# Projection bias products on two halves of the TensorE array, and a new order of the work on every engine

### Which function is being tuned?

```python
y = depthwise_conv3x3(x, conv_w) + conv_b           # 64 channels
y = einsum('bhwc,vc->bhwv', y, proj_w) + proj_b     # 64 -> 256, the projection of this case
h = rmsnorm(gelu(y)) * norm_w
n = layernorm(h)                                    # attention
q, k, v = heads(n @ Wq + bq), heads(n @ Wk + bk), heads(n @ Wv + bv)
q, k = softmax(q, -1), softmax(k, -1)
context = einsum('bhnd,bhne->bhde', k, v)
a = q @ context / (q * k.sum(tokens)).sum(-1) + q
h = h + a @ Wo + bo
f = layernorm(gelu(layernorm(h) * g1 + b_1 @ ternary(w1).T + b1)) * g2 + b_2
out = h + f @ ternary(w2).T + b2
```

### Which lines change?

The four bias products of a projection use 64 rows of the array each instead of 128: image half `j` takes rows `64j` to `64j + 63`, and the two halves' products stand next to each other in the list, so that a product on the upper half follows one on the lower. For this the bias rows are prepared twice (on partitions 0 and 32, and on 64 and 96): ScalarE writes four bias columns instead of two, and VectorE scales all 128 partitions in one instruction and forms two low parts. The other part of the change is a new order of the calls in the lists of TensorE, VectorE, ScalarE and GpSimd, over the whole kernel; the work of the calls is the same. The core of the diff (the rest is of the same kind, calls moved by a few places):

```diff
                             mm(psP[j][:, u * D:(u + 1) * D], conv[part, a // 2 % 2, token:token + P], proj[part, :], start=(u == 0), stop=False,
                                skip_group_check=True)
                     pe.wait_ge(S["biases"], 1)
-                    for j in range(2):
-                        for u in range(2):
-                            ins = mm(psP[j][:, u * D:(u + 1) * D], unit_rows[:], proj_bias[:], start=False, stop=True, skip_group_check=True)
-                        ins.then_inc(S["proj_done"], 1)
+                    for u in range(2):
+                        for j in range(2):
+                            part = slice(j * C, (j + 1) * C)
+                            ins = mm(psP[j][:, u * D:(u + 1) * D], unit_rows[part, :], proj_bias[part, :], start=False, stop=True,
+                                     skip_group_check=True)
+                            if u == 1:
+                                ins.then_inc(S["proj_done"], 1)
...
                 convolve(1, 2)
-                conv_bias()
                 convolve(1, 3)
                 convolve(1, 4)
                 convolve(1, 5)
                 convolve(1, 6)
+                conv_bias()
                 convolve(1, 7)
                 convolve(1, 8)
                 spread_rows(0, "consts", 0)
                 convolve(2, 5)
+                convolve(2, 6)
                 project(0, "consts", 0, "consts", 0)
-                convolve(2, 6)
                 convolve(2, 7)
                 convolve(2, 8)
                 spread_rows(1, "consts", 0)
                 project(1, "ssq_done", 1, "ssq_done", 2)
                 convolve(3, 5)
+                convolve(3, 6)
                 project(2, "ssq_done", 3, "ssq_done", 4)
-                convolve(3, 6)
                 convolve(3, 7)
                 convolve(3, 8)
                 project(3, "ssq_done", 5, "ssq_done", 6)
@@ -542,51 +545,51 @@
                 project(4, "ssq_done", 7, "ssq_done", 8)
                 transpose_x(1, 0, "xTlo_done", 1)
...
                 transpose_q(0, 0, "mT_out", 1)
                 transpose_q(0, 1, "kv_ready", 1)
-                fold_b1(0, "tot_out", 1)
                 attend(0, 0, "shift_done", 19)
                 attend(0, 1, "shift_done", 20)
-                fold_b1(1, "ssq_done", 16)
+                fold_b1(0, "tot_out", 1)
                 attend(0, 2, "num_done", 1)
                 attend(0, 3, "num_done", 2)
                 logits(10, 0, "num_done", 3)
...
                 transpose_q(1, 1, "yT_out", 2)
-                transpose_q(2, 0, "qT_out", 3)
+                fold_b1(1, "ssq_done", 16)
                 attend(1, 0, "h2_done", 1)
                 attend(1, 1, "h2_done", 2)
+                transpose_q(2, 0, "qT_out", 3)
                 attend(1, 2, "num_done", 5)
                 attend(1, 3, "num_done", 6)
...
                 def bias_columns():
                     act.wait_ge(S["cols_in"], 16)
                     act.wait_ge(S["const_step"], 2)
-                    for part in (0, 32):
+                    for part in (0, 32, 64, 96):
                         ins = fn(bias_cols[0:C, part:part + 1], cols[0:C, CONVB:CONVB + 1], ACT.Copy)
                     ins.then_inc(S["bias_cols_done"], 1)
...
                 load_columns()
+                early_gelu()
                 diagonal(0)
                 diagonal(1)
                 diagonal(2)
-                bias_columns()
                 diagonal(3)
                 diagonal(4)
+                bias_columns()
                 diagonal(5)
                 diagonal(6)
                 diagonal(7)
                 diagonal(8)
                 take_conv(1)
                 take_rows(0)
-                early_gelu()
                 gelu_y(0, 0)
                 gelu_y(0, 1)
                 square_y(0, 0)
                 square_y(0, 1)
-                high_wo()
                 take_rows(1)
                 gelu_y(1, 0)
+                square_y(1, 0)
                 gelu_y(1, 1)
-                square_y(1, 0)
                 square_y(1, 1)
                 high_weights()
                 gelu_y(2, 0)
...
                     nc.gpsimd.memset(proj_bias[:], 0.0).then_inc(step, 1)
                     pool.wait_ge(step, 5)
-                    for at in (0, 32):
-                        nc.gpsimd.memset(two_rows[:, at:at + 1], 1.0).then_inc(step, 1)
+                    quarters = two_rows[:].rearrange("p (a b) -> p a b", b=32)
+                    for at in (0, 2):
+                        nc.gpsimd.memset(quarters[:, at:at + 2, 0:1], 1.0).then_inc(step, 1)
                     nc.gpsimd.memset(mask[:], 1.0).then_inc(step, 1)
...
                 constants()
+                late_constants()
                 weigh(0, 0)
                 weigh(0, 1)
+                centre_weights(0)
+                centre_weights(1)
                 epsilons(0)
-                centre_weights(0)
                 weigh(1, 0)
-                centre_weights(1)
                 weigh(1, 1)
                 power_z(0)
...
                 def split_proj_bias():
                     dve.wait_ge(S["consts"], 1)
-                    for part in (0, 32):
+                    for part in (0, 32, 64, 96):
                         nc.vector.memset(unit_rows[part:part + 1, :], 1.0 / BROW)
                     dve.wait_ge(S["conv_bias_done"], 1)
-                    ts(proj_bias[0:1, :], psK[1][0:1, 0:D], BROW, None, ALU.mult)
-                    step(ts(proj_bias[32:33, :], psK[1][32:33, 0:D], BROW, None, ALU.mult))
-                    stt(proj_bias[32:33, :], psK[1][32:33, 0:D], BROW, proj_bias[32:33, :], ALU.mult, ALU.subtract).then_inc(S["biases"], 1)
+                    step(ts(proj_bias[:], psK[1][:, 0:D], BROW, None, ALU.mult))
+                    stt(proj_bias[32:33, :], psK[1][32:33, 0:D], BROW, proj_bias[32:33, :], ALU.mult, ALU.subtract)
+                    stt(proj_bias[96:97, :], psK[1][96:97, 0:D], BROW, proj_bias[96:97, :], ALU.mult, ALU.subtract).then_inc(S["biases"], 1)
 
                 def split_wo():
                     dve.wait_ge(S["wohi_done"], 1)
...
                 low_xT(0, 1)
+                split_weights()
                 gather_z(2)
-                split_weights()
                 convolve(4, 0)
                 stats_z(3, 0)
                 convolve(4, 1)
+                low_xT(1, 0)
                 stats_z(3, 1)
+                top(0, 0)
+                low_xT(1, 1)
+                shift(0, 0)
+                top(0, 1)
                 convolve(4, 2)
                 gather_z(3)
-                top(0, 0)
-                convolve(4, 3)
-                low_xT(1, 0)
-                top(0, 1)
-                shift(0, 0)
-                low_xT(1, 1)
                 shift(0, 1)
                 stats_z(4, 0)
+                top(1, 0)
                 low_xT(2, 0)
-                top(1, 0)
+                shift(1, 0)
                 stats_z(4, 1)
                 low_xT(2, 1)
```

More of the change, by code:

```diff
@@ L670, in _ @@
                 transpose_g(0, 7, "glo_done", 6)
+                down(0, 3)
+                up(1, 4)
+                transpose_g(1, 0, "glo_done", 7)
                 down(0, 4)
-                transpose_g(1, 0, "glo_done", 7)
-                up(1, 4)
+                down(0, 5)
                 up(1, 5)
-                down(0, 5)
                 transpose_g(1, 1, "glo_done", 8)
                 down(0, 6)
+                transpose_y(3, 0, "glo_done", 9)
                 down(0, 7)
-                transpose_y(3, 0, "glo_done", 9)
                 transpose_y(3, 1, "glo_done", 10)
@@ L924, in _ @@
                 norm_z(0, 2)
+                norm_z(0, 3)
                 gelu_y(3, 0)
-                norm_z(0, 3)
-                square_y(3, 0)
+                gelu_y(3, 1)
                 take_xT(0, 0)
                 take_xT(0, 1)
-                gelu_y(3, 1)
+                square_y(3, 0)
+                square_y(3, 1)
                 norm_z(1, 0)
@@ L948, in _ @@
                 take_xT(2, 0)
+                square_y(5, 0)
+                take_xT(2, 1)
+                exps(0)
                 norm_z(3, 0)
@@ L965, in _ @@
                 gelu_y(6, 0)
+                take_xT(4, 0)
                 gelu_y(6, 1)
                 square_y(6, 0)
+                take_xT(4, 1)
                 square_y(6, 1)
-                take_xT(4, 0)
-                take_xT(4, 1)
-                gelu_y(7, 0)
                 norm_z(5, 0)
                 norm_z(5, 1)
-                gelu_y(7, 1)
                 norm_z(5, 2)
                 norm_z(5, 3)
+                gelu_y(7, 0)
+                gelu_y(7, 1)
+                take_xT(5, 0)
+                square_y(7, 0)
                 exps(3)
-                take_xT(5, 0)
                 take_xT(5, 1)
-                square_y(7, 0)
+                high_wo()
+                add_magnitudes(0)
                 square_y(7, 1)
+                exps(4)
                 norm_z(6, 0)
```

(226 more changed lines are left out.)

160 lines of the change are left out of this document (70 added, 90 removed).

### What does the profiler show before the change?

One profiled execution on the slowest core, in us unless ns is written; L12 is line 12 of the kernel. 1 busy time (PEld: TensorE's weight loads), 2 busy tenths in 40 slices (PEclk: granted clock), 3 DMA queues, 4 the chain that ended last, 5 costly groups with the idle time before them and its releaser, 6 DMA issues.

```text
span 222.2 us, 4359 instructions; the slowest of 8 cores (221.1 to 222.2 us)
## 1 busy us (share of the span) xinstructions
PE 210.3 (95%) x1450; PEld 162.6 (73%) x1450; DVE 184.3 (83%) x381; ACT 158.5 (71%) x369; POOL 131.0 (59%) x220
## 2 busy tenths in 40 slices
PE   7997979989999999999899999999999999999974
PEld 5753446777889888888578767888877778767764
DVE  2807699999999797998899797889989799878774
ACT  4277897998887999402315259997989696999840
POOL 3018997889889968440392998956591807440040
PEclk9999999999999999999999999999999999999999
DMA  6996000000000000000000000000002000200202
GB/s 144 269 296 227 10 1 1 0 3 0 3 0 0 1 3 1 0 3 0 0 0 3 0 1 3 1 0 4 0 0 97 0 0 3 97 0 3 94 0 97
DMA packets 4108, 7.61 MB, mean 34 GB/s; under 512 B 499, under 2 KB 2677, under 8 KB 3830
## 3 DMA queue, kind: packets, MB, share of 16 engines
q1 hardware_dynamic: 3936, 7.31, 10.6%
q10 hardware_dynamic: 150, 0.02, 0.1%
HBM read 5.23 MB, written 2.10 MB: 33 GB/s over the span
## 4 chain that ended last, share of the span: by engine, by line
PE 82%; DVE 13%; issue 3%; ACT 1%; POOL 0%; DVEq 0%; ACTq 0%; POOLq 0%
PE psM L366 13%; PE psP L477 12%; PE psK L357 11%; PE psM L498 10%; PE psX L485 6%; PE psM L312 5%; PE psK L457 4%; PE psK L436 3%; PE psP L328 2%; DVE psM L1503 2%; DVE mx L1537 2%; PE psX L280 2%; DVE stA L1511 2%; PE psX L466 2%; PE psX L340 2%
## 5 line engine op out<-in xcount | busy, mean ns | idle before, releaser
L477 PE MATMUL psP<-w1T,xs 128*128 128x512 f16 x128 | 31.7, 379 | 0.0
L366 PE MATMUL psM<-xs,e_keys 128*128 128x256 f32 x128 | 29.3, 381 | 0.0
L1671 DVE SCALAR_TENSOR_TENSOR e_keys<-psX,g2c,xs 128x512 f16<-128x512 f32 x32 | 23.7, 746 | 5.7 <-ACT xs L874 5.6
L357 PE MATMUL psK<-wqk_hi,xT_hi 128*128 128x256 f16 x96 | 26.2, 272 | 0.9 <-DVE xs L1632 0.5
L357 PE MATMUL psK<-wqk_hi,xT_lo 128*128 128x256 f16 x96 | 26.2, 273 | 0.0
L357 PE MATMUL psK<-wqk_lo,xT_hi 128*128 128x256 f16 x96 | 26.2, 272 | 0.0
L366 PEld LDWEIGHTS psM<-xs,e_keys 128*128 128x128 f32 x128 | 23.6, 190 | 3.1 <-POOL e_keys L1188 0.2
L861 ACT ACTIVATE late<-psP,gelu_scale 128x512 f32<-128x512 f32 x32 | 22.0, 689 | 5.3 <-PE psP L477 4.7
L1589 DVE COPY psP<-b_bc 128x512 f32<-128x512 f32 x32 | 21.8, 685 | 2.8 <-ACT late L861 2.6
L498 PE MATMUL psM<-w2T,xs 128*128 128x256 f16 x104 | 24.0, 273 | 0.0
L498 PE MATMUL psM<-w2T,e_keys 128*128 128x256 f16 x104 | 24.0, 273 | 0.0
(11 more groups left out here) (194 smaller groups left out, 558.4 us busy)
## 6 DMA issues: line engine op xcount, KB each, us to landing
late<-in_w SPq DMA_DIRECT2D x2, 1024.0 KB, 13.1
out<-y SPq DMA_DIRECT2D x6, 256.0 KB, 2.2
xpad<-in_x SPq DMA_DIRECT2D x3, 264.0 KB, 7.0
late<-in_wqk SPq DMA_DIRECT2D x1, 512.0 KB, 8.3
b_bc<-in_b SPq DMA_DIRECT2D x1, 512.0 KB, 10.8
out<-y SPq DMA_DIRECT2D x4, 128.0 KB, 1.8
xpad<-in_x SPq DMA_DIRECT2D x1, 330.0 KB, 3.0
wv<-in_wv SPq DMA_DIRECT2D x1, 256.0 KB, 7.6
```

Source lines behind the costliest of these rows:

```text
L357: ins = mm(dst, xa[:, a, h, tok], wa[:, h, w], start=(u == 0 and k == 0), stop=(k == len(parts) - 1), skip_group_check=True)
L366: ins = mm(psM[0][:, h * D:(h + 1) * D], e_keys[:, a % ER, t, h * P:(h + 1) * P], xs[:, a % XR, t, :], start=(a == 0 and t == 0 and h == 0 ...
L477: ins = mm(psP[s % 2][:], xa[:, h, t * P:(t + 1) * P], w1T[:, h, n], start=False, stop=(k == len(parts) - 1), skip_group_check=True)
L1671: stt(g_lo[:, c % HB, :], psX[c % 2][:], g2c[:, c:c + 1], g_hi[:, c % HB, :], ALU.mult, ALU.subtract).then_inc(S["glo_done"], 1)
```

### What were the times without the change?

| quantity | before |
|---|---|
| median of 3 runs | 224.02 us (224.01 to 224.21) |
| the profiled execution's own time | 223.96 us |
| its span on the slowest core | 222.2 us (cores: 221.1 to 222.2) |
| TensorE matmul busy | 210.3 us, 95% |
| VectorE busy | 184.3 us, 83% |
| ScalarE busy | 158.5 us, 71% |
| GpSimd busy | 131.0 us, 59% |
| granted TensorE clock | 1.000 on seven cores, 0.999 on the slowest |
| chain that ended last | PE 82%, DVE 13%, issue 3%, ACT 1% |

### Did it help?

Run time went up by 1.4%.

The changed kernel takes 227.11 us in the median (226.31 to 227.84 in 4 runs) against 224.01 us before: the ratio is 1.0138, with a 95% interval of 1.0125 to 1.0152. The forecast was 222.4 us, in a range of 220.8 to 223.8 us. Here and in the experiments, ratios and counts of cores leave out executions in which the cores of one die took over 1% longer than those of the other (one execution in each of two experiments, none of the changed kernel; the medians in us include them).

A forecast was written before the change was run, and what follows sets the result against it. The prediction took TensorE to bound the kernel (busy 95% of the span, 82% of the chain). Bias products 1.1 us plus moved fold 0.5 us gave 224.0 - 1.6 = 222.4 us, range 220.8 to 223.8 us.

The forecast's parts named there:

- strongest counter-case: Moved calls on VectorE, ScalarE or GpSimd delay releases TensorE waits for: 2.5 us of new waits, 224.9 us; chance of slower 0.09.
- forecast gain of 1.6 us: Whole kernel: 1.1 us from shorter bias products plus 0.5 us from moving the feed-forward bias fold.
- The saving that falls into idle time is absorbed: Group 1's bias products: their 0.22 us falls before TensorE's 1.50 us gap and was counted as no gain.
- The moves in TensorE's list count as zero: TensorE's list, apart from the feed-forward bias fold: no gaps to fill, so the moved calls were taken as zero.
- Side by side, a group saves 0.22 us: Four bias products of each group: half-row neighbours stream together, about 0.23 us instead of 0.45, saving 0.22 us.
- Five of the eight savings lie on the chain, 1.1 us: Groups 0, 2, 5, 6 and 7 are on TensorE's chain: 5 x 0.22 = 1.1 us gained.
- The fold of the feed-forward bias fills a wait, 0.5 us: The 0.86 us fold moves behind the first attention products: VectorE starts denominators sooner, the fold fills a wait, 0.5 us gained.

### Why was the prediction wrong?

**The main cause.** The changed kernel is 1.4% slower because TensorE's granted clock falls from 2.4 to 1.2 GHz on 19 of 32 cores, where it never fell before (0 of 240 cores over the comparisons here); on the five such cores of the profiled execution it fell around 12 us, around 22 us or both. Within the changed kernel, a core at full clock took 221.8 us in the median, at a mean clock of 0.992 it took 222.85, at 0.984 it took 224.6 and at 0.977 it took 225.8. The slowest core of the profiled execution, at 0.977, was at half clock from 12.0 to 15.4 us and from 22.2 to 29.0 us. The measured time is that of the slowest of eight cores, so one disturbed core is enough. With both falls taken away (the convolution's bias product put back to its old place, and products of zeros put into TensorE's idle time at 20 us) all 80 cores stayed at 0.998 or more and the time was 223.82 us, a ratio of 0.9994 (0.9984 to 1.0003) to the kernel before. The forecast did not mention the clock and named no path by which the change could lower it. Its strongest counter-case was late releases from VectorE, ScalarE or GpSimd worth 2.5 us; one such wait did appear and costs about 0.75 us at full clock (below), but the loss of 3.1 us came from TensorE's clock. Nor is the forecast gain of 1.6 us there once the falls are gone: 223.82 us against 224.00 us of the kernel before in the same comparison, a difference within the noise.

**The saving that falls into idle time is absorbed.** This was the step that failed most, together with the moves counted as zero (next). The forecast let the saving of the second projection vanish in a gap of TensorE and gave it a price of zero. The gap ends when VectorE has done its last tap of the convolution's block 2. On core 7 before, VectorE's timeline has

```profile
18.05 3.13 DVE L1503 SCALAR_TENSOR_TENSOR psM<-xpad,cols,psM 128x512 f32<-128x512 f32 x4 [7.66 <-PE psM L312]
21.21 0.75 DVE L1503 SCALAR_TENSOR_TENSOR conv<-xpad,cols,psM 128x512 f32<-128x512 f32 x1
```

and TensorE goes on at 22.07, right behind 21.96. These five taps wait for TensorE's last tap of block 2, which stands in front of the second projection, so a shorter projection doesn't bring their end forward. TensorE's gap grew from 1.50 to 1.83 us, and on some cores the clock fell inside it or up to 1.6 us behind it. With the shorter bias products alone, in the old order, 14 of 32 cores fell and the kernel took 225.93 us (ratio 1.0082). With products as short, but over all 128 rows and half of the columns (half of the bias left out), the gap was 1.72 us, 30 of 72 cores fell, and it took 225.73 us (ratio 1.0050). With the 1.83 us filled by 15 products of zeros the changed kernel went from 227.11 to 224.95 us. So an absorbed saving was not free. One fall makes a core about 1.0 to 1.3 us longer; in the old order the slowest core lost 1.8 us, and there the profiled execution has a core that fell at 22 us and again at 32 us.

**The moves in TensorE's list count as zero.** Wrong. The products for the convolution's bias (64 rows, then 1 row) moved from before the fourth tap of block 1 to behind the seventh, two taps in front of the products that spread one row over 128 partitions. Between 8.8 and 12.2 us only 1.1 us were then matmuls over all rows, though TensorE was busy throughout, and the clock fell around 12 us on four cores of the profiled execution. With these products alone put back, the profiled execution had no fall there and the kernel took 224.88 instead of 227.11 us. With the idle time filled alone 20 of 56 cores still fell, and with both 0 of 80. The Trainium skill, "TensorE: Matmul & The Clock Gate", in its part on the clock gate, describes a monitor that sets TensorE's clock by how busy the engine has lately been, with the two levels of 1.2 and 2.4 GHz. The trace agrees on the levels (0.50 and 1.00). But the busy share of the profile did not announce the fall: TensorE was busy for 2.00 of 2.00 us in the stretch from 10 to 12 us.

**Side by side, a group saves 0.22 us.** Right in size, in part by luck: 0.23 us, from 1.51 to 1.28 us for a projection with its bias. The forecast had the four bias products take 0.23 instead of 0.45 us; they take 0.31, and the other 0.09 us come from their beginning sooner behind the projection's own products (0.97 instead of 1.06 us).

**Five of the eight savings lie on the chain, 1.1 us.** Too much. In the old order the cores at full clock went from 221.85 to 221.6 us in the median, 0.25 us; between two cores whose warm-up ended at the same time the last product came 0.61 us earlier (218.57 against 219.18 us). The count of five was wrong by the forecast's own rule: group 5's bias products start at 41.37 us, inside the stretch from 27.59 to 47.77 us that it took to be held by VectorE, so four groups were left. TensorE's timeline of core 7 before:

```profile
41.37 0.61 PE L333 MATMUL psP<-proj_bias,unit_rows 128*128 128x256 f16 x4
```

Of the earlier savings part ends in waits: TensorE's wait for ScalarE in front of the first transposes grew from 0.95 to 1.29 us, besides the gap. In the new order the same products are worth 0.8 us at full clock, 222.6 to 221.8 us, about what the new order itself costs there (0.75 us).

**The fold of the feed-forward bias fills a wait, 0.5 us.** Nothing. The first transposes of the context stage began 0.36 us earlier than before (101.87 against 102.23 us, on two cores whose warm-up ended at the same time) and the products behind the whole stage, at 125.45 against 125.81 us, still 0.36 us earlier. The fold used to cover the wait for the transposed queries, and without it that wait came out (timeline of TensorE, the changed kernel):

```profile
107.03 1.25 PE L439 MATMUL psK<-kv,qT 128*128 128x144 f32 x8 [0.69 <-ACT qT L842]
108.11 1.03 PE L385 MATMUL psP<-w1T,lnb 128*128 128x512 f16 x4
```

The fold, 0.86 us on the chain before, had stood right in front of these products. Moved behind them it left 0.69 us idle, and filled two later waits of 0.25 and 0.52 us: an even exchange.

**Where the new order loses at full clock.** The stretch from 37 to 52 us, of the kernel before and then of the changed one, both on a core at full clock, shows TensorE busy for 14.02 and 13.04 of 15 us; the line behind them is from the timeline of the changed kernel:

```profile
37.00:52.00 15.00, 14.02 (x119) 11.19 (x117) 14.91 (x34) 14.97 (x38) 13.07 (x32) 1.00 0.00 1
```

```profile
37.00:52.00 15.00, 13.04 (x114) 10.37 (x112) 14.63 (x34) 14.50 (x36) 12.30 (x26) 1.00 0.00 1
```

```profile
46.47 0.28 PE L360 MATMUL psK<-wqk_hi,xT_hi 128*128 128x256 f16 x1 [1.52 <-DVE xT_lo L1533]
```

The largest wait in it, 1.52 us for VectorE's low half of the transposed tokens, is new. The changed kernel was 0.66 us ahead at its first key logits (36.50 against 37.16 us) and 0.16 us ahead at the first sum of keys (51.96 against 52.12 us). With the new order and the full-row products, the same two points came 0.18 us ahead (36.98 us) and 0.61 us behind (52.73 us): 0.79 us lost in this stretch, about all of the 0.75 us that the order costs at full clock. Which of the many moved calls of VectorE made it late was not tried.

**Open.** The second fall at 32 us, seen in the old order with the short products on one core of each profiled execution, was not taken apart; it follows a first fall at 22 us on those cores, with waits of 1.17 and 0.61 us, or 1.06 and 0.60 us, in front of it, and cores that had no fall at 22 us had none at 32 us. What decides on which cores the clock falls isn't shown either: cores with the same products and the same idle time kept it.

### What carries over to other kernels?

Price a saving on TensorE also where it falls into a wait: more idle time can lower the clock for the work behind it, and the price is paid at half speed. Here the idle time stood behind products over 64 rows and 1 row; whether these thin products are needed for the fall was not tested. Before moving products of one or few rows, look at what stands around them, not only at whether a gap opens; and after any change read the clock of every core, since the slowest of eight makes the time. Where a gap can't be closed, products of zeros into a part of PSUM that nobody reads at that time, sized to the gap, can hold the clock; here they didn't lengthen the span of the cores at full clock (221.6 against 221.8 us).

### What was not expected of the hardware?

The change that matters is small: with 1.50 us of idle time at 20 us no core of 240 fell, with 1.72 us and the products in front of it 0.22 us shorter 30 of 72 did, in lists that are otherwise the same. The length of the idle time alone doesn't decide: on three cores of the changed kernel, which had come back from a first fall at 15.4 us, the clock fell again at about 22.1 to 22.2 us, 0.9 to 1.2 us into the idle time and so sooner than the 1.50 us with which no core of the kernel before fell. The clock can fall while TensorE is busy without a break, on products mostly of 64 rows and of 1 row (8.8 to 12.2 us). And which cores fall changes from run to run of the same program, with spans that come in steps (221.8, 222.85, 224.6 and 225.8 us), so the changed kernel's time spreads over 1.5 us in 4 executions, where that of the kernel before spreads over 0.7 us in 30 (223.66 to 224.40).
